# A DLRM tower on one core: one table tensor, gathers of 8 samples by 16 features, units of 32 samples

## What was changed

All tables lie in one DRAM tensor, and a gather takes 8 samples by 16 features (row numbers: the id plus the first row of its table, added by VectorE). Ten tables are one-hot (nine of 1000 rows in 8 blocks, one of 1250 rows in 10, blocks now 128 rows high), one feature is gathered by tiles, 16 by blocks: 68 gathers. Their ids are no longer broadcast by DMA: they are loaded once, copied to float, and TensorE spreads one row over the partitions ("spread"), from where ScalarE copies it to `ids_rows`. Three table buffers instead of two; VectorE makes the one-hot blocks before it splits the low part. TensorE's warm-up has 40 products instead of 14. The batch is worked on in 16 units of 32 samples: a unit's four transposes, then its grams; layers stand between units. All dots go through DRAM, in groups of 128, 128, 128, 96 and 32 samples; square and fold are gone.

```diff
-WARM_UP = 14
+WARM_UP = 40
-RAWS = 3
+TABLES = 3
 ...
+GROUPS = [(0, 128), (128, 128), (256, 128), (384, 96), (480, 32)]
 ...
+    order.append(("spread", 0, 0))
+    turned = 0
+    for i in range(PICKED):
+        if i + 1 < PICKED:
+            order.append(("spread", i + 1, 0))
         order.append(("onehot", i, 0))
+        if i >= 2 and i % 2 == 0:
+            if i == 2:
+                order.extend(("extra", e, 0) for e in range(EXTRA))
+            else:
+                order.append(("turn", turned, 0))
+                turned += 1
+    waiting = []
+    for u in range(UNITS):
+        while turned < min(u + 2, UNITS):
+            order.append(("turn", turned, 0))
+            turned += 1
+        order.append(("gram", u, 0))
+
+        if u % 4 == 2 and u >= 4:
+            waiting = layers(u // 4 - 1)
+        if u < UNITS - 1 and waiting:
+            n = 3 if u % 4 == 2 else 2
+            order.extend(waiting[:n])
+            waiting = waiting[n:]
+    order.extend(waiting)
+    order.extend(layers(LAST))
 ...
+            for g, (first, n) in enumerate(GROUPS):
+                last_unit = (first + n) // UNIT
+                sp.wait_ge(gram_read_act, last_unit)
+                sp.wait_ge(gram_read_dve, last_unit)
+                sp.dma_start(scratch[g][:, 0:FEATURES * n], dots_of(g)).then_inc(dots_out[g], 16)
+                sp.dma_start(scratch[g][:, FEATURES * n:], dots_of(g)[:, 0:STEPS * n]).then_inc(dots_out[g], 16)
+                sp.wait_ge(dots_out[g], 32)
 ...
+                    sp.dma_start(pairs[0:PAIR_PART, c, first:first + n], src).then_inc(pairs_in[first // P], 16)
 ...
+            for u in range(UNITS):
+                for x in range(UNIT_GATHERS):
+                    n = EXTRA * TILES + u * UNIT_GATHERS + x
+                    pool.indirect_dma_start(raw[:, n, :], None, tables,
+                                            bass.IndirectOffsetOnAxis(ap=row_index[:, n:n + 1], axis=0))\
+                        .then_inc(rows_in[u], 16)
 ...
+                if kind == "spread":
+                    i = t
+                    if i == 0:
+                        pe.wait_ge(picks_float, 1)
+                        pe.wait_ge(ones_made, 1)
+                    if i >= 2:
+                        pe.wait_ge(ids_made, i - 1)
+                    pe.matmul(spread_ps[:, i % 2, 0:BATCH], pick_one[:, i:i + 1].broadcast_to([PICKED, P]),
+                              pick_r[:, :], start=True, stop=True).then_inc(spread_done, 1)
+                    continue
 ...
+            def take_ids(i):
+                act.wait_ge(spread_done, i + 1)
+                if i >= IDS_SLOTS:
+                    act.wait_ge(hot_made, hots_by_dve(i - IDS_SLOTS + 1))
+                    act.wait_ge(away_made, i - IDS_SLOTS + 1)
+                act.copy(ids_rows[:, i % IDS_SLOTS, :], spread_ps[:, i % 2, 0:BATCH]).then_inc(ids_made, 1)
 ...
+                if kind == "spread":
+                    if t >= 1:
+                        take_ids(t)
+                        split_hi(t)
+                        last_block(t)
 ...
+            make_hot(0)
             split_lo(0)
+            dve.memset(vec[:, :, FEATURES:], 0.0).then_inc(padded, 1)
             for step in order:
                 kind, t, g = step
+                if kind == "spread":
+                    if t >= 1:
+                        make_hot(t)
+                        split_lo(t)
```

More of the change, by code:

```diff
@@ L40 @@
 QUAD = 4
-QUADS = P // QUAD
 ROWS = [1000, 12500, 1250, 1250, 12500, 125000, 1250, 1250, 1250, 1000, 1000, 1250, 1250, 1000, 1000, 12500,
         1250, 1250, 1250, 12500, 1000, 12500, 1000, 12500, 1000, 1000, 1250]
[L45 to L58, removed]
-RAWS = 3
-IDS_SLOTS = 3
-SPLITS = 3
+EXTRA = 1
+BLOCK = 16
+SAMPLES = P // BLOCK
+PICKED = FEATURES - EXTRA - BLOCK
+BY_SIZE = sorted(range(FEATURES), key=lambda f: (ROWS[f], f))
+PICK_FEATURES = BY_SIZE[:PICKED]
+EXTRA_FEATURES = BY_SIZE[PICKED:PICKED + EXTRA]
+BLOCK_FEATURES = BY_SIZE[PICKED + EXTRA:]
+SLOT_FEATURE = PICK_FEATURES + EXTRA_FEATURES + BLOCK_FEATURES
+BLOCK_SLOT = PICKED + EXTRA
+FIRST_ROW = {}
+for _f in SLOT_FEATURE:
+    FIRST_ROW[_f] = sum(ROWS[_g] for _g in SLOT_FEATURE[:SLOT_FEATURE.index(_f)])
+ALL_ROWS = sum(ROWS)
+CHUNKS = [-(-ROWS[f] // P) for f in PICK_FEATURES]
+CHUNKS_MAX = max(CHUNKS)
+CHUNK_FIRST = [sum(CHUNKS[:i]) for i in range(PICKED + 1)]
+TABLES = 3
+SPLITS = 3
+IDS_SLOTS = 3
+HOT_SLOTS = 16
+UNIT = 32
+UNITS = BATCH // UNIT
+UNIT_GATHERS = UNIT // SAMPLES
+GATHERS = BATCH // SAMPLES
+UNIT_QUADS = UNIT // QUAD
+INDICES = TILES * EXTRA + GATHERS
+GROUPS = [(0, 128), (128, 128), (256, 128), (384, 96), (480, 32)]
+GROUP_OF_UNIT = [next(g for g, (a, n) in enumerate(GROUPS) if a <= u * UNIT < a + n) for u in range(UNITS)]
+GROUP_MAX = max(n for _, n in GROUPS)
+GROUPS_TO_TILE = [sum(a + n <= (t + 1) * P for a, n in GROUPS) for t in range(TILES)]
 LAST = TILES - 1
-WARM_UP = 14
-DVE_BLOCKS = CHUNKS - 1
-FIRST_HOT = 5
-HOT_SLOTS = 2 * CHUNKS
+WARM_UP = 40
 STEPS = (FEATURES - 1) // 2
 WIDE = FEATURES + STEPS
-GRAM_QUADS = 8
-GRAMS = QUADS // GRAM_QUADS
 QUAD_COLUMNS = (QUAD - 1) * 32 + FEATURES
@@ L125, in plan, with layers @@
[L125 to L144, removed]
+    def layers(t):
+        return [("layer1", t, o) for o in range(OUT1)] + [("layer2", t, o) for o in range(OUT2)] + [("layer3", t, 0)]
+    order.append(("spread", 0, 0))
@@ L145, in plan, with build @@
+    order.extend(waiting)
+    order.extend(layers(LAST))
     return order
-def build(nc, ids, pick_ids, dense, tables, w1, b1, w2, b2, w3, out):
+def build(nc, index, index_base, pick_ids, dense, tables, w1, b1, w2, b2, w3, out):
     order = plan()
-    turn_use = {s: n for n, s in enumerate(s for s in order if s[0] in ("turn", "fold"))}
+    turn_use = {s: n for n, s in enumerate(s for s in order if s[0] in ("turn", "extra"))}
     acc_use = {s: n for n, s in enumerate(s for s in order if s[0] in ("onehot", "layer1", "layer2", "layer3"))}
-    gram_use = {s: n for n, s in enumerate(s for s in order if s[0] == "gram")}
@@ L163, in sem @@
             return ctx.enter_context(nc.semaphore(name))
-        ids_sb = sb("ids_sb", [P, TILES * FEATURES], I32)
+        index_in = sb("index_in", [P, INDICES], I32)
+        base = sb("base", [P, INDICES], I32)
+        row_index = sb("row_index", [P, INDICES], I32)
         identity = sb("identity", [P, P])
[L167 to L181, removed]
+        row_number_i = sb("row_number_i", [P, len(set(CHUNKS)), CHUNKS_MAX], I32)
+        row_number = sb("row_number", [P, len(set(CHUNKS)), CHUNKS_MAX])
+        minus_row = sb("minus_row", [P, len(set(CHUNKS))])
+        away = sb("away", [P, BATCH], F16)
+        pick_i = sb("pick_i", [PICKED, BATCH], I32)
+        pick_r = sb("pick_r", [PICKED, BATCH], F32R)
+        pick_one = sb("pick_one", [PICKED, PICKED], F32R)
+        ids_rows = sb("ids_rows", [P, IDS_SLOTS, BATCH])
+        raw = sb("raw", [P, INDICES, DIM])
+        table = sb("table", [P, TABLES, CHUNKS_MAX * DIM])
+        table_hi = sb("table_hi", [P, SPLITS, CHUNKS_MAX * DIM], F32R)
+        table_lo = sb("table_lo", [P, SPLITS, CHUNKS_MAX * DIM], F32R)
+        vec = sb("vec", [DIM, BATCH, 32])
         pairs = sb("pairs", [P, PAIR_CHUNKS, BATCH])
@@ L187, in build @@
         b2_sb = sb("b2_sb", [P, OUT2])
+        with nc.sbuf_tensor("hot", [P, HOT_SLOTS, BATCH], F32R) as hot:
+            pass
+        dots = sb("dots", [32, 2, FEATURES * GROUP_MAX])
         h1 = table[:, 0, 0:HIDDEN1].rearrange("p (o b) -> p o b", o=OUT1)
-        h2 = table[:, 0, HIDDEN1:HIDDEN1 + 2 * HIDDEN2].rearrange("p (r o b) -> p r o b", r=2, o=OUT2)
-        y = table[0:1, 1, 0:BATCH]
-        turn_ps = ps("turn_ps", [P, 2, TURN, P])
+        h2 = table[:, 1, 0:2 * HIDDEN2].rearrange("p (r o b) -> p r o b", r=2, o=OUT2)
+        y = table[0:1, 2, 0:BATCH]
+        turn_ps = ps("turn_ps", [P, 2, 4, P])
         acc_ps = ps("acc_ps", [P, 2, 512])
[L195 to L203, removed]
+        gram_ps = ps("gram_ps", [P, 2, UNIT_QUADS, P])
+        spread_ps = gram_ps[:, :, :, :].rearrange("p r q c -> p r (q c)")
+        scratch = [nc.dram_tensor(f"scratch{g}", [FEATURES, WIDE * n], F32, kind="Internal").ap()
+                   for g, (_, n) in enumerate(GROUPS)]
+        index_here = sem("index_here")
+        base_here = sem("base_here")
+        pick_here = sem("pick_here")
+        table_in = [sem(f"table_in{r}") for r in range(TABLES)]
         weights_in = sem("weights_in")
         dense_in = sem("dense_in")
-        rows_in = [[sem(f"rows_in{t}_{g}") for g in range(TURNS)] for t in range(TILES)]
-        dots_out = sem("dots_out")
-        pairs_in = [sem(f"pairs_in{t}") for t in range(LAST)]
+        extra_in = sem("extra_in")
+        rows_in = [sem(f"rows_in{u}") for u in range(UNITS)]
+        dots_out = [sem(f"dots_out{g}") for g in range(len(GROUPS))]
+        pairs_in = [sem(f"pairs_in{t}") for t in range(TILES)]
         y_out = sem("y_out")
```

(217 more changed lines are left out.)

133 lines of the change are left out of this document (33 added, 100 removed).

## The computation

```python
e = jnp.stack([tbl_0[ids[:, 0]], ..., tbl_26[ids[:, 26]]], axis=1)      # 512 x 27 x 128
dot = jnp.einsum('bnd,bmd->bnm', e, e)
z = dot.reshape(512, 27 * 27)[:, idx]          # idx: the 351 pairs i < j
h = jnp.concatenate([z, dense_ctx], axis=1)    # 367
h = jnp.maximum(h @ W_top1 + b_top1, 0.0)      # 512
h = jnp.maximum(h @ W_top2 + b_top2, 0.0)      # 256
y = h @ W_top3
```

## The kernel as it stood

| what | value |
|---|---|
| time, median of 3 | 127.83 us |
| the profiled execution's own time, its span | 126.31 us, 124.5 us |
| TensorE matmul, ScalarE, VectorE, GpSimd busy | 105.8, 63.3, 51.3, 76.8 us |
| TensorE busy in 20 to 40, 40 to 60, 60 to 80, 80 to 100 us | 18.43, 14.68, 17.07, 19.78 us |
| TensorE busy in 100 to 110, 110 to 124.5 us | 8.92, 12.25 us |
| granted clock where one-hot products run: 12 to 14, 14 to 20, 20 to 60 us | 0.50, 0.72, 1.00 |
| three products of 512 columns in a row at full clock start at | 17.41, 17.64, 17.88 us |
| chain that ended last, largest shares | GpSimd gathers 33%, TensorE 33%, DMA 18% |
| busy of grams, layer 1, layer 2, layer 3, transposes | 30.1, 12.2, 8.3, 2.3, 10.6 us |

### Profiler output for the unedited kernel

How to read it: one execution, slowest core, us unless ns; L and a number is a source line. 1 busy time by engine, 2 the same in 40 slices (tenths; PEclk the granted TensorE clock), 3 DMA queues, 4 the chain that set the end, 5 groups by cost and what they waited for, 6 DMA issues and landing times.

```text
span 124.5 us, 1955 instructions
## 1 busy us (share of the span) xinstructions
PE 105.8 (85%) x718; PEld 93.7 (75%) x718; DVE 51.3 (41%) x109; ACT 63.3 (51%) x118; POOL 76.8 (62%) x79
## 2 busy tenths in 40 slices
PE   5943999998977859499399999399999969999993
PEld 5932778885755637377499999299998959989991
DVE  5166488797594939390023433201440000442000
ACT  4015328769585674697422645254345653450443
POOL 3877788888787878888787878787878720000000
PEclk9996579999999999999959999999999999999999
DMA  3694775877858699733121253453216320000000
GB/s 63 185 237 155 230 237 148 231 180 169 239 142 228 144 226 264 197 95 98 54 63 42 81 181 104 149 177 97 67 47 214 89 81 0 0 5 0 0 5 1
DMA packets 7755, 15.33 MB, mean 123 GB/s; under 512 B 2233, under 2 KB 3798, under 8 KB 7665
## 3 DMA queue, kind: packets, MB, share of 16 engines
q1 hardware_dynamic: 5442, 10.48, 30.7%
q0 software_dynamic: 2304, 4.72, 14.1%
HBM read 13.54 MB, written 1.66 MB: 122 GB/s over the span
## 4 chain that ended last, share of the span: by engine, by line
POOL 33%; PE 33%; DMA 18%; issue 10%; SPq 3%; DVE 2%; ACT 0%
POOL raw L309 33%; PE gram_ps L358 18%; DMA scratch<-dots 7%; PE acc_ps L405 6%; DMA raw<-in_tbl,ids_sb 5%; DMA pairs<-scratch 5%; PE acc_ps L413 4%; SPq L287 3%; PE gram_ps L369 2%; DVE dots L543 2%; DMA ids_sb<-in_ids 2%; PE turn_ps L341 1%; PE acc_ps L419 1%; SPq L278 0%; ACT table L499 0%
## 5 line engine op out<-in xcount | busy, mean ns | idle before, releaser
L309 POOL DMA_INDIRECT raw<-in_tbl,ids_sb x72 | 76.0, 1055 | 23.1 <-issue 21.6
L388 PE MATMUL acc_ps<-hot,table_hi 125*128 125x512 f32 x72 | 31.2, 433 | 9.6 <-ACT hot L443 5.7
L543 DVE COPY dots<-gram_ps 27x216 f32<-27x216 f32 x32 | 12.2, 380 | 43.8 <-PE gram_ps L358 43.6
L358 PE MATMUL gram_ps<-vec 128*123 128x108 f32 x256 | 30.1, 281 | 0.0
L390 PE MATMUL acc_ps<-hot,table_lo 125*128 125x512 f32 x72 | 29.7, 412 | 0.0
L358 PEld LDWEIGHTS gram_ps<-vec 128*123 128x123 f32 x256 | 29.5, 197 | 0.2
L511 DVE TENSOR_SCALAR hot<-ids_rows,row_number 125x512 fp32r<-125x512 int32 x63 | 25.8, 480 | 3.2 <-DMA ids_rows<-in_pick_ids 3.2
L388 PEld LDWEIGHTS acc_ps<-hot,table_hi 125*128 125x128 f32 x72 | 14.6, 203 | 15.3 <-ACT hot L443 7.8
L429 ACT CAST table_hi<-table 125x1024 fp32r<-125x1024 f32 x9 | 9.4, 1050 | 22.7 <-DMA table<-in_tbl 22.7
L478 ACT COPY dots<-gram_ps 27x216 f32<-27x216 f32 x32 | 10.5, 329 | 19.0 <-PE gram_ps L358 18.8
L390 PEld LDWEIGHTS acc_ps<-hot,table_lo 125*128 125x128 f32 x72 | 14.5, 202 | 2.7
(11 more groups left out here) (24 smaller groups left out, 37.6 us busy)
## 6 DMA issues: line engine op xcount, KB each, us to landing
table<-in_tbl SPq DMA_DIRECT2D x9, 448.0 KB
ids_rows<-in_pick_ids SPq DMA_DIRECT2D x9, 250.0 KB
raw<-in_tbl,ids_sb POOLq DMA_INDIRECT x72, 3.7
scratch<-dots SPq DMA_DIRECT2D x3, 364.5 KB
scratch<-dots SPq DMA_DIRECT2D x3, 175.5 KB
pairs<-scratch SPq DMA_DIRECT2D x9, 58.5 KB
w_sb<-in_w SPq DMA_DIRECT2D x1, 512.0 KB
table<-in_tbl SPq DMA_DIRECT2D x9, 52.0 KB
```

Of the source, the lines that this page charges most:

```text
L309: pool.indirect_dma_start(raw[:, t % RAWS, n - PICKED, :], None, tables[f], bass.IndirectOffsetOnAxis(ap=ids_sb[:, at:at + 1], axis=0))\
L358: last = pe.matmul(gram_ps[0:QUAD_COLUMNS, use % 2, x, 0:QUAD * FEATURES], quad.rearrange("d s f -> d (s f)")[:, 0:QUAD_COLUMNS], quad[:, ...
L388: pe.matmul(bank, table_hi[:, i % SPLITS, c * DIM:(c + 1) * DIM], rows, start=(c == 0), stop=False)
L543: last = dve.tensor_copy(dots_at(t, s, g), gram_read(s, use))
```

## A guess before measuring

It took TensorE to bound the kernel, nearly without a gap once the grams start, and the grams to wait for all ten one-hot tables. 127.8 + 6 + 5 - 3 us and some clock loss gave 136 us, range 128 to 143.

## Measured

The edit cost 15.3% of the run time.

The changed kernel takes 145.58 us (median of 10 runs, 144.51 to 147.06) against 127.61 us for the kernel before (10 runs): 1.153 times as long, 95% interval 1.145 to 1.161. It is slower by 18 us. The execution that was profiled took 147.03 us, with a span of 145.2 us; that of before took 126.31 us with a span of 124.5, so the two traces lie 20.7 us apart, some 3 us more than the medians. Ratios and their intervals leave out executions over 1.5% longer than the fastest of the same kernel, the times are medians of all, and by the faster executions alone the differences in the experiments change by less than 1 us.

A forecast was written before the change was run, and what follows sets the result against it.

The forecast's parts named there:

- The gathers: GpSimd: 68 gathers instead of 72 save 5 us, ending near 97 us, well before TensorE asks for them.
- The start: Before the first one-hot product: 40 warm-up products hold TensorE until about 13 us; first product near 18 us, against 11.37.
- The pace of the one-hot stage: One-hot tables before the grams: about 4.8 us a table, ten ending near 66 us; grams at 67 instead of 61, plus 6.
- way to the other side: One-hot stage at TensorE's 3.9 us a table, grams at 57 us, end at 124 us; faster by over 2%: 0.09.
- The end: Last 32 samples through DRAM: some 9 us, a third covered; plus 5 with a first-group wait, minus 3 for square and fold.
- early wait: After the grams begin: a wait for the first group of dots through DRAM, counted within the plus 5 us.
- some clock loss: TensorE's clock may sag in idle time near the start; added to the sum without a size of its own.

## Looking back

### Why the prediction was wrong

The prediction was 136 us, in a range of 128 to 143; the kernel took 145.58 us against 127.61. Slower was right, and so were the places; two terms were too small.

The main cause is that the change moved the start of the grams (the products of four samples each) from 61.2 to 74.0 us, and then put 7.9 us more behind them. In the kernel before, the grams waited for gathers; in the changed one they wait for the last of ten tables that are looked up by one-hot products, and that chain begins late and got longer. With the warm-up cut back from 40 to 14 products the kernel took 139.72 us, with nine one-hot tables instead of ten 141.56 us, without the last samples' way through DRAM (their pairs replaced by those of other samples) 137.97 us, and with all three 128.58 us, 1.006 times the kernel before (0.992 to 1.020). So these three parts account for 17.0 of the 18.0 us. As the third of them was left out with nothing in its place, and the kernel before did that job with some 3 us of work, up to some 3 us of the loss may lie elsewhere.

- **The gathers.** The prediction had the four saved gathers worth nothing, because they would leave the path. That held: GpSimd's share of the chain that ended last fell from 33% to 0%, and nine tables with four gathers more made the kernel faster, not slower.
- **The start.** It had the first one-hot product near 18 us, since the spread of the ids stands behind 40 warm-up products. It came at 18.94 us. Cutting the warm-up to 14 brought it to 12.88 us and 5.9 us of the time back. The 26 additional products bought no clock either: TensorE idled 4.64 us after them and the spread, and the granted clock was 0.50 (1.2 GHz) from 18.9 to 24.8 us; with 14 products it idled 4.59 us and the clock was 0.50 from 12.9 to 17.5 us. The Trainium skill, "TensorE: Matmul & The Clock Gate", section "What's actually happening", says that an idle TensorE is granted 1.2 GHz and a busy one 2.4; the trace agrees, with 0.43 us for a one-hot product at 19.7 us and 0.23 at 25.1.
- **The pace of the one-hot stage: the first step that failed.** The prediction took 4.8 us a table, ten tables in 48 us and the grams at 67 us. The stage took 54.0 us and the grams came at 74.0. It had seen a chain over two tables (copy out of a table's products, ids of the table after next, its blocks, its low split; with the products some 9.6 us by its figures), but left out the copy of gathered rows that stands in ScalarE's order between (0.66 us), the handoffs, the half clock of the first table and the two more blocks of the table of 1250 rows. Two tables took 10.7 us in the middle of the stage, and the first table, from its first product to its copy, 6.7 us. Nor did it hold its 4.8 us against the kernel before, whose trace has 5.2 us a table. That it is this chain, and not load, was shown by putting the spread of the ids two tables ahead: the stage fell to 47.0 us and the time to 138.92. The prediction's way to the other side, 124 us, had the stage run at TensorE's own pace of 3.9 us a table once the broadcasts of the ids were gone and a third table buffer was there. The transfers did leave the stage's waits: ScalarE waited 22.7 us for tables before and not at all after. But the pace went from 5.2 to 5.4 us, since this order then held it; no run changed the broadcasts or the buffer alone.
- **The end: the second step that failed.** The prediction had 5 us for the way of the last samples' dots through DRAM and an early wait, less 3 us for the transposes that did this job before: plus 2. Its own figures, 9 us of which a third is covered, leave 6 us even without the early wait, so the 5 was too low by its own working. Measured, grams to the end grew by 7.9 us. TensorE waits 9.1 us for pairs instead of 3.2; after the last wait, of 5.7 us, the clock is 0.50 and layer 1 takes 5.46 us instead of 2.79. The prediction's terms add to 135.8 us, so its "some clock loss" has 0.2 us in the 136. Without the last group's way through DRAM the kernel took 7.6 us less and layer 1 took 2.93.
- **Small groups.** The last group of 32 samples was cut so that little is left for the end. Its store (a quarter of the bytes) still took 1.81 us where one of 128 samples took 4.00, and its way back 2.04 where that of 128 took 2.77; and it stood until 129.0 us behind the group of 96 in the same queue, though its dots were out by 126.9. The Trainium skill, "DMA: Bandwidth & Descriptors", section "Anatomy of one DMA — SWDGE (gpsimd) path", gives a DMA issued from GpSimd a fixed cost of about 2.0 us, most of it completion. The transfers here come from another queue, and the store's 1.81 us is already below that figure; what the trace shows is the same shape, a quarter of the bytes for 45% and 74% of the time.

What is left open: how much of the time after the grams' start is due to the units of 32 samples themselves. TensorE's waits for pairs grew by 5.9 us and the last layer 1 by 2.7, and some 3 us of work went, so some 2 of the 7.9 us are not placed. Without the last way through DRAM that part took 63.0 us (73.5 to 136.5), against 63.3 before with the transposes for the last tile in it, so it is at most some 3 us by these two traces.

### What to carry to other kernels

Before you take load off the engine that the chain names, find what the work behind it needs next, and when that will be ready: here the gathers left the path and the one-hot tables, nearly 13 us later, took their place. When work is spread over in-order engines, write down the chain of one item through all of them, every foreign instruction in between included, and divide by how many items are under way; running one item further ahead was worth 6.7 us here with the engines' loads unchanged. A wait of TensorE late in the kernel was paid twice here, by its 5.7 us and by 2.5 us of lower clock in what followed, and 26 more warm-up products, with 4.6 us of idle time behind them, bought no clock.

### What was not expected of the hardware

A gather of the same size took 0.94 us or up to 2.74 us of GpSimd. From 70 us on, where VectorE does little, 26 gathers took 24.5 us, 0.94 each; between 20 and 60 us, with VectorE busy with one-hot blocks and low splits for 31.0 of 40 us, 24 took 32.8 us, 1.37 each. The longest one of the changed kernel stands beside a fill of VectorE:

```profile
19.96 2.74 POOL L313 DMA_INDIRECT raw<-in_tables,row_index  x1 [0.30 <-issue]
...
19.33 2.19 DVE L522 MEMSET vec<- 128x2560 f32 x1 [0.49 <-issue]
```

The Trainium skill, "SBUF — State Buffer", section "SBUF: two separate sides", says that GpSimd cannot write the descriptors of its DMAs while VectorE runs an operation that holds the port pair they share. The trace agrees in when it happens: gathers that start while VectorE makes blocks or low splits are mostly the long ones, while those that start in its gaps (26.42, 36.83 and 46.88 us), and from 70 us on even those beside its copies of dots out of PSUM, took 0.94 or 0.95. In the traces of the changed kernel and of all five runs above, one gather began during this fill and took 2.74 or 2.75 us; that the fill is such an operation is not shown. No run here took VectorE's work away to prove the cause, and it cost the changed kernel nothing, since its gathers were off the path.
